# Value products of a decoder block in fp32r parts, with the value vector applied after the product

**Profile.** The page is one execution under the profiler, slowest core; times in us unless marked ns, Lnnn a source line. Parts: engine busy times, 40 slices in busy tenths (PEclk is TensorE's granted clock), DMA queues, the critical chain, the costliest instruction groups (busy, mean ns, idle before and its releaser), DMA issues.

```text
span 2430.9 us, 49988 instructions
## 1 busy us (share of the span) xinstructions
PE 2389.4 (98%) x15308; PEld 2075.0 (85%) x15308; DVE 1883.5 (77%) x4439; ACT 1501.8 (62%) x4776; POOL 1033.8 (43%) x835
## 2 busy tenths in 40 slices
PE   8999999999999999999999999999999999999996
PEld 6898888888888898888988888888898988988885
DVE  6778778778777787777877777877778778788777
ACT  4674847648376483855748557484674847648374
POOL 5461633616245162451615426154361633616331
PEclk9999999999999999999999999999999999999998
DMA  6022121321113120221201212112122121221100
GB/s 228 10 96 78 36 70 71 96 79 46 60 71 105 70 76 30 88 87 71 88 35 71 87 71 96 56 54 75 71 96 78 36 70 71 96 79 43 63 37 35
DMA packets 51333, 174.70 MB, mean 72 GB/s; under 512 B 5024, under 2 KB 5152, under 8 KB 47008
## 3 DMA queue, kind: packets, MB, share of 16 engines
q1 hardware_dynamic: 51104, 171.65, 20.1%
HBM read 138.08 MB, written 33.55 MB: 71 GB/s over the span
## 4 chain that ended last, share of the span: by engine, by line
PE 55%; issue 21%; POOL 18%; ACT 4%; DVE 2%; POOLq 1%; DMA 0%; ACTq 0%; SPq 0%; DVEq 0%
PE bank L402 10%; PE bank L404 10%; PE bank L403 10%; POOL e_buf L1130 8%; PE bank L413 7%; PE bank L424 7%; POOL c_part L1115 3%; POOL c_part L1080 3%; PE bank L446 3%; POOL yr L1135 3%; PE bank L568 2%; PE bank L494 2%; ACT e_buf L808 2%; PE bank L627 1%; ACT c_part L868 1%
## 5 line engine op out<-in xcount | busy, mean ns | idle before, releaser
L880 ACT ACTIVATE e_buf<-bank,qmin 128x64 f32<-128x64 f32 x1024 | 310.6, 326 | 147.9 <-DVE e_buf L1451 146.7
L1130 POOL TENSOR_TENSOR e_buf<-e_buf,qrden 128x512 f32<-128x512 f32 x256 | 268.8, 1053 | 225.7 <-DVE qrden L1466 220.2
L402 PE MATMUL bank<-m_part,t_part 128*128 128x256 f32 x1024 | 311.3, 304 | 4.1 <-DVE t_part L1475 1.5
L402 PE MATMUL bank<-ct_part,t_part 128*128 128x256 f32 x1024 | 307.8, 301 | 1.2
L403 PE MATMUL bank<-ct_part,t_part 128*128 128x256 f32 x1024 | 289.0, 282 | 0.0
L404 PE MATMUL bank<-ct_part,t_part 128*128 128x256 f32 x1024 | 289.0, 282 | 0.0
L403 PE MATMUL bank<-m_part,t_part 128*128 128x256 f32 x1024 | 288.9, 282 | 0.0
L404 PE MATMUL bank<-m_part,t_part 128*128 128x256 f32 x1024 | 288.5, 282 | 0.0
L1324 DVE TENSOR_TENSOR t_part<-bank,t_part 128x512 fp32r<-128x512 f32 x256 | 173.7, 689 | 127.7 <-ACT t_part L819 125.5
L1125 POOL TENSOR_TENSOR rstd<-ve,minus_half 128x2 f32<-128x2 f32 x47 | 32.5, 691 | 516.6 <-DVE ve L1365 513.9
L819 ACT ACTIVATE t_part<-bank 128x512 fp32r<-128x512 f32 x256 | 149.7, 598 | 163.6 <-PE bank L404 138.2
(11 more groups left out here) (171 smaller groups left out, 7083.9 us busy)
## 6 DMA issues: line engine op xcount, KB each, us to landing
xt_buf<-in_xt SPq DMA_DIRECT2D x64, 512.0 KB, 5.9
xa<-in_x SPq DMA_DIRECT2D x64, 512.0 KB, 4.9
raw<-in_ctxt SPq DMA_DIRECT2D x64, 512.0 KB, 3.5
raw<-in_ctx SPq DMA_DIRECT2D x62, 512.0 KB, 5.0
out<-x SPq DMA_DIRECT2D x31, 1024.0 KB, 3.9
x<-in_ctx SPq DMA_DIRECT2D x2, 512.0 KB, 7.6
x<-in_bt SPq DMA_DIRECT2D x1, 1024.0 KB, 8.7
out<-x SPq DMA_DIRECT2D x2, 512.0 KB, 3.1
```

The costliest lines, as they stand in the source:

```text
L402: mm(dst, stat(HI), mov(HI), start=first, stop=False)
L880: one = activation(e_buf[:, o + h * LD:o + (h + 1) * LD], bank("q", s)[:, h * LD:(h + 1) * LD], ACT.Exp, bias=qmin[:, s % 2, h:h + 1], sca ...
L1130: tt(v, v, qrden[:, n % 2, :].unsqueeze(2).to_broadcast([P, LH, LD]), ALU.mult).then_inc(q_norm, 1)
```

**Starting point.**

| | before |
|---|---|
| median of three runs | 2432.19 us |
| the profiled execution | 2432.66 us |
| its span | 2430.9 us |
| TensorE (PE) busy | 2389.4 us, 98% |
| VectorE (DVE) busy | 1883.5 us, 77% |
| ScalarE (ACT) busy | 1501.8 us, 62% |
| GpSimd (POOL) busy | 1033.8 us, 43% |
| value products, L424 on PE | 175.3 us, 384 instructions |
| xv, L1102 on POOL | 164.5 us, 128 instructions |
| mean granted TensorE clock | 0.996 |

**Task.**

```python
Q = xh * q_bind
K = xh * k_bind
V = xh * v_bind
scores = jnp.einsum('bthd,bshd->bhts', Q, K) * scale
attn = jnp.where(causal, jax.nn.sigmoid(scores * 4.0), 0.0)
out = jnp.einsum('bhts,bshd->bthd', attn, V)
...
x = _layernorm(x + out, axis=-1)
```

**Change tried.** TensorE now takes the value products as three fp32r products of high and low parts of the probabilities (`pp`) and of x itself (`xp`). ScalarE makes the high parts, GpSimd the low ones. GpSimd no longer multiplies x by the value vector; VectorE multiplies the product by it on the way out of PSUM into `av_out`, and GpSimd adds that to x (`x_add`), after which VectorE takes the statistics. `prob` has one buffer in place of two. The diff, cut to its core:

```diff
-        prob = sb("prob", [P, 2, 3, P])
+        prob = sb("prob", [P, 3, P])
-        xv = sb("xv", [P, 2, CT_, HD])
+        xp = sb("xp", [P, 2, CT_, HD], F32R)
+        pp = sb("pp", [P, 2, 3, P], F32R)
+        av_out = sb("av_out", [P, CT_, HD])
...
             def av(i, h):
-                pe.wait_ge(prob_ready, i * H + h + 1)
-                pe.wait_ge(xv_made, (i * H + h) * 2 + 2)
+                pe.wait_ge(pp_lo, i * H + h + 1)
+                pe.wait_ge(xp_lo, i * H + h + 1)
                 for t in range(CT_):
                     free(i, "av", h, t)
                     for s in range(t + 1):
-                        last = mm(bank("av", h, t)[:, :], prob[:, h % 2, s + t, :], xv[:, h % 2, s, :],
-                                  start=s == 0, stop=s == t)
+                        last = three(bank("av", h, t)[:, :], lambda p: pp[:, p, s + t, :],
+                                     lambda p: xp[:, p, s, :], s == 0, s == t)
...
+            def x_hi_part(i, h):
+                act.wait_ge(x_loaded[h], i * 16 + 16)
+                if h > 0:
+                    act.wait_ge(*full(i, "av", h - 1, 1))
+                activation(xp[:, HI, :, :], xa[:, :, h * HD:(h + 1) * HD], ACT.Copy).then_inc(xp_hi, 1)
+
+            def prob_hi_part(i, h):
+                act.wait_ge(prob_ready, i * H + h + 1)
+                if h > 0:
+                    act.wait_ge(*full(i, "av", h - 1, 1))
+                activation(pp[:, HI, :, :], prob[:], ACT.Copy).then_inc(pp_hi, 1)
...
-            def xv_make(i, h, tiles=range(CT_)):
...
-                for t in tiles:
-                    tt(xv[:, h % 2, t, :], xa[:, t, cols], vb[:, cols], ALU.mult).then_inc(xv_made, 1)
+            def x_lo_part(i, h):
+                pool.wait_ge(xp_hi, i * H + h + 1)
+                tt(xp[:, LO, :, :], xa[:, :, h * HD:(h + 1) * HD], xp[:, HI, :, :].bitcast(F32),
+                   ALU.subtract).then_inc(xp_lo, 1)
+
+            def prob_lo_part(i, h):
+                pool.wait_ge(pp_hi, i * H + h + 1)
+                tt(pp[:, LO, :, :], prob[:], pp[:, HI, :, :].bitcast(F32), ALU.subtract).then_inc(pp_lo, 1)
+
+            def x_add(i, h):
+
                 cols = slice(h * HD, (h + 1) * HD)
+                for t in range(CT_):
+                    pool.wait_ge(*freed(i, "av", h, t))
+                    tt(xa[:, t, cols], xa[:, t, cols], av_out[:, t, :], ALU.add).then_inc(x_added, 1)
...
             def heads(i, ffn):
+                if ffn:
+                    x_lo_part(i, 0)
+                    prob_lo_part(i, 0)
                 ct_split_lo(i, 0)
                 if ffn:
                     root(i - 1, 1)
-                    xv_make(i, 1)
...
                 for c in range(1, CH):
                     ct_split_lo(i, c)
-                for h in (2, 3) if ffn else (1, 2, 3):
-                    xv_make(i, h)
-                if ffn:
-                    root(i - 1, 2)
...
+                x_add(i, 0)
+                for h in range(1, H):
+                    x_lo_part(i, h)
+                    prob_lo_part(i, h)
+                    if h == H - 1 and ffn:
+                        root(i - 1, 2)
+                    x_add(i, h)
...
             def residual(i, h, tiles=range(CT_)):
...
                 for t in tiles:
                     dve.wait_ge(*full(i, "av", h, t))
-                    v.tensor_tensor(xa[:, t, cols], xa[:, t, cols], bank("av", h, t)[:, :],
-                                    ALU.add).then_inc(bank_free[bank_of("av", h, t)], 1)
+                    v.tensor_tensor(av_out[:, t, :], bank("av", h, t)[:, :], vb[:, cols],
+                                    ALU.mult).then_inc(bank_free[bank_of("av", h, t)], 1)

             def residual_stats(i, h):
                 for t in range(CT_):
-                    dve.wait_ge(*freed(i, "av", h, t))
+                    dve.wait_ge(x_added, (i * H + h) * CT_ + t + 1)
                     v.bn_stats(stats[:, 0, t, h, :], xa[:, t, h * HD:(h + 1) * HD]).then_inc(ln_stats[0], 1)
```

More of the change, by code:

```diff
@@ L230, in build @@
         ln_done = [sem(f"ln_done{k}") for k in range(3)]
-        x1_hi, x1_lo, xv_made = sem("x1_hi"), sem("x1_lo"), sem("xv_made")
+        x1_hi, x1_lo, x_added = sem("x1_hi"), sem("x1_lo"), sem("x_added")
+        xp_hi, xp_lo, pp_hi, pp_lo = sem("xp_hi"), sem("xp_lo"), sem("pp_hi"), sem("pp_lo")
         q_min, q_sub, q_exp = sem("q_min"), sem("q_sub"), sem("q_exp")
@@ L758, in tanh @@
                 act.wait_ge(*full(i, "qk", h))
-                activation(prob[:, h % 2, :, :].rearrange("p a t -> p (a t)"), bank("qk", h)[:, 0:3 * P], ACT.Tanh,
+                activation(prob[:].rearrange("p a t -> p (a t)"), bank("qk", h)[:, 0:3 * P], ACT.Tanh,
                            scale=2.0 * HD ** -0.5).then_inc(bank_free[bank_of("qk", h)], 1)
+            def x_hi_part(i, h):
[8 more added lines that the diff above has]
+                activation(pp[:, HI, :, :], prob[:], ACT.Copy).then_inc(pp_hi, 1)
             def c_split_hi(i, c):
@@ L950, in heads @@
                         x2t_hi_parts(i, j)
+                    x_hi_part(i, 0)
+                    prob_hi_part(i, 0)
                 ct_split_hi(i, 0)
@@ L957, in heads @@
                     tanh(0, 0)
+                    x_hi_part(0, 0)
+                    prob_hi_part(0, 0)
                 if ffn:
@@ L973, in heads @@
                 g_scale(i, 0)
+                x_hi_part(i, 1)
                 gt_copy(i, 0)
+                prob_hi_part(i, 1)
                 m_hi_part(i, 0)
@@ L983, in heads @@
                 et_hi_parts(i, 1, 2)
+                x_hi_part(i, 2)
                 et_hi_parts(i, 1, 3)
+                prob_hi_part(i, 2)
                 g_scale(i, 1)
                 tanh(i, 3)
+                x_hi_part(i, 3)
                 if not ffn:
@@ L989, in heads @@
                 gt_copy(i, 1)
+                prob_hi_part(i, 3)
                 m_hi_part(i, 1)
@@ L1091, in ct_split_lo @@
                 pool.sem_inc(raw_used, 1)
-            def xv_make(i, h, tiles=range(CT_)):
[L1094 to L1099, removed]
+            def x_lo_part(i, h):
[6 more added lines that the diff above has]
+            def x_add(i, h):
                 cols = slice(h * HD, (h + 1) * HD)
-                for t in tiles:
-                    tt(xv[:, h % 2, t, :], xa[:, t, cols], vb[:, cols], ALU.mult).then_inc(xv_made, 1)
+                for t in range(CT_):
+                    pool.wait_ge(*freed(i, "av", h, t))
+                    tt(xa[:, t, cols], xa[:, t, cols], av_out[:, t, :], ALU.add).then_inc(x_added, 1)
             def late_lo_parts():
-                pool.wait_ge(xv_made, H * CT_)
+                pool.wait_ge(x_added, H * CT_)
                 pool.wait_ge(late_hi, 1)
@@ L1138, in linear @@
                 ahead = {10: lambda: c_split_lo(nxt, 0, [0]), 11: lambda: c_split_lo(nxt, 0, [1]),
-                         13: lambda: c_split_lo(nxt, 1, [0]), 14: lambda: c_split_lo(nxt, 1, [1]),
-                         15: lambda: xv_make(nxt, 0, [0])}
+                         13: lambda: c_split_lo(nxt, 1, [0]), 14: lambda: c_split_lo(nxt, 1, [1])}
                 for s in range(3, NT_):
@@ L1152, in linear @@
                 y_root(i, 5)
-                if nxt is not None:
-                    xv_make(nxt, 0, [1])
                 y_root(i, 6)
@@ L1166, in heads @@
                     root(i - 1, 1)
-                    xv_make(i, 1)
+                else:
+                    x_lo_part(i, 0)
+                    prob_lo_part(i, 0)
                 for c in range(1, CH):
                     ct_split_lo(i, c)
-                for h in (2, 3) if ffn else (1, 2, 3):
-                    xv_make(i, h)
-                if ffn:
-                    root(i - 1, 2)
-                else:
+                x_add(i, 0)
[5 more added lines that the diff above has]
+                    x_add(i, h)
+                if not ffn:
                     late_lo_parts()
@@ L1184, in first @@
                     c_split_lo(0, c)
-                xv_make(0, 0)
             def rest(i):
@@ L1265, in probs @@
                 dve.wait_ge(*freed(i, "qk", h))
-                v.scalar_tensor_tensor(prob[:, h % 2, :, :], prob[:, h % 2, :, :], 1.0, halfmask[:], ALU.add,
+                v.scalar_tensor_tensor(prob[:], prob[:], 1.0, halfmask[:], ALU.add,
                                        ALU.mult).then_inc(prob_ready, 1)
@@ L1346, in residual @@
                 cols = slice(h * HD, (h + 1) * HD)
+                if isinstance(i, int):
+                    dve.wait_ge(vb_ready, h + 1)
+                elif h == 0:
+                    dve.wait_ge(x_added, i * H * CT_)
+                if h > 0:
+                    dve.wait_ge(x_added, (i * H + h) * CT_)
                 for t in tiles:
                     dve.wait_ge(*full(i, "av", h, t))
-                    v.tensor_tensor(xa[:, t, cols], xa[:, t, cols], bank("av", h, t)[:, :],
```

(9 more changed lines are left out.)

**Estimate beforehand.** TensorE, busy 98% of the span, was taken as the bound: a 4.0 to 4.4 us stall less 1.4 us of shorter products nets 2.5 to 2.9 us per batch, 40 to 46 us in all; 2475 us, between 2452 and 2505.

**After the run.** The kernel now needs 3.9% more time.

| | before | after |
|---|---|---|
| median | 2432.07 us (4 runs) | 2526.7 us (4 runs, 2524.84 to 2528.13) |
| ratio | | 1.0386, 95% interval 1.0368 to 1.0404 |
| span of the profiled execution | 2430.9 us | 2523.1 us |
| PE busy | 2389.4 us | 2402.0 us |
| POOL busy | 1033.8 us | 1253.7 us |

The change costs 94.6 us, 3.9%. The ratios of the experiments are to runs of the kernel before made beside them, with medians of 2433.04 and 2433.58 us.

What follows compares the result with a forecast made beforehand.

Steps and rivals of the forecast that it cites:

- the direction: Whole kernel: slower by over 0.2% was given a chance of 0.86, faster 0.10, within 0.2% 0.04.
- the stall: Behind head 0, VectorE's statistics wait for GpSimd's addition to x; TensorE goes on 4.0 to 4.4 us later per batch.
- the sum: Per batch: head 0's delay of 4.0 to 4.4 us less 1.4 us from heads 1 to 3, net 2.5 to 2.9 us.
- The shorter products: Value products on TensorE: about 2.1 us per head in place of 2.58, about 31 us less over 16 batches.
- One reading under it: GpSimd's list, head 0: the last context split is held back by ScalarE.
- The end at 1077.4 us: GpSimd's list, head 0: the last context split ends at about 1077.4 us, ahead of two additions ending near 1080.
- The clock: After the idle stretch: the granted clock may be lower for a while, which widens the range upwards; no size given.
- The gains of heads 1 to 3: TensorE's shorter products of heads 1 to 3 stand against the stall with 1.4 us per batch.
- fitting into idle time: ScalarE's and GpSimd's other additions mostly fit into idle time; head 2's split is tight, perhaps costing some tenths.

**Why the prediction was wrong.**

The prediction was 2475 us, between 2452 and 2505. Measured were 2526.7 us. It had the direction and the stall right, and the sum wrong.

**The main cause of the measured slowdown.** VectorE's list has the statistics of head 0 ahead of two operations that TensorE needs, and the statistics now wait for an addition that GpSimd's list has behind all four context splits. Each batch VectorE stood for 6.7 us at the statistics, and TensorE 4.2 us at the third context chunk. With nothing moved but this one addition, to ahead of GpSimd's third split, the kernel took 2470.7 us in place of 2526.7, so the place of the addition is worth 56 of the 94.6 us. With the fp32 products left as they were and no parts made, it took 2561.7 us: the rest of the change, which is the new place of the value vector and of the addition, one buffer for the probabilities and the new order of heads 2 and 3, costs 128 us by itself, and the fp32r products with all the work for their parts give some 35 us back.

**What held.**
- The shorter products: 2.07 us per head in place of 2.58, as forecast (0.48 us less, 31 us in all). Set on top of the new arrangement, the fp32r parts took off 35 us.
- The stall: forecast was that TensorE goes on 4.0 to 4.4 us late, with head 0's shorter product counted. Laid beside the trace of before, it went on 3.9 us late. The mechanism and the place are those forecast, and the size is just under it. (One reading under it was loose: ScalarE held back GpSimd's third split, by 6.73 us, and the last one only followed it. The end at 1077.4 us is right.)

**The step that failed** is the sum: that behind the stall everything only shifts, and that against it stand the full 1.4 us of the shorter products of heads 1 to 3. That gave 2.5 to 2.9 us per batch (its own terms give 2.6 to 3.0). Measured were 5.49 us per batch (154.65 less 149.16), 82 us over 15 batches. The first of these is 10.1 us longer than before, the others 5.2 us on average. Another 10 us of the span are ahead of the first value product (3.5 us) and in the last batch with the end. Between heads 0 and 1 the kernel lost 86 us, of which the stall is 62; over heads 1 to 3, where 23 us were to come back, it lost another 1 us. Two terms were missing and one was too large:

1. *The clock.* Beside the idle stretch the granted clock was 0.50, which is 1.2 of 2.4 GHz, for 3.4 us in nine batches and for 6.8 us in seven; context products took 0.41 us in place of 0.28, and TensorE fell back by another 1.3 us in the eighth batch and 2.3 us in the seventh. The prediction named this only as something that widens the range. In the seventh batch the clock was down already when TensorE went on:

```profile
969.50:976.20 6.70, 5.77 (x26) 5.68 (x27) 5.93 (x26) 0.45 (x2) 0.00 (x0) 0.50 0.07 10
970.43 0.58 PE L405 MATMUL bank<-ct_part,t_part 128*128 128x256 f32 x1 [4.22 <-DVE t_part L1358]
970.81 0.42 PE L406 MATMUL bank<-ct_part,t_part 128*128 128x256 f32 x1
```

   What the clock is worth by itself is less: with 16 extra products in the idle stretch it stayed at 0.995, but the time did not move (2525.5 us), as VectorE was then held and TensorE stood for the mask in its place; with VectorE's key scaling also taken out of GpSimd's way it was 2512.2 us. The Trainium skill, page "TensorE: Matmul & The Clock Gate", section "Part 1: The HAM clock gate", has the same two levels, half rate by default and after idleness; the trace agrees with 0.50 and 1.00.

2. *The gains of heads 1 to 3.* The shorter product of head 2 came through whole (13.71 to 13.21 us). That of head 1 came through by 0.15 us of 0.5; why is open. From head 3 to the next batch's head 0 the distance grew, from 100.63 to 100.89 us, where it should have shrunk to 100.1. There VectorE has little slack in the trace of before, where it is busy 5.60 of 6 us and TensorE does not wait for it:

```profile
1123.00:1129.00 6.00, 6.00 (x45) 5.60 (x44) 5.60 (x15) 4.76 (x8) 0.69 (x1) 1.00 0.76 306
```

   The change puts a wait for GpSimd's addition into VectorE's list there, and TensorE now stands for VectorE's low part of the third chunk, 0.17 us in the eighth batch and 0.51 us in the fifth:

```profile
1174.28 0.69 DVE L1395 BATCH_NORM_STATS2 stats<-xa 128x6 f32<-128x512 f32 x1 [0.28 <-POOL xa L1132]
1177.57 0.39 PE L405 MATMUL bank<-ct_part,t_part 128*128 128x256 f32 x1 [0.17 <-DVE t_part L1358]
714.04 0.39 PE L405 MATMUL bank<-ct_part,t_part 128*128 128x256 f32 x1 [0.51 <-DVE t_part L1358]
```

   With the fp32 products and no parts, the wait at these statistics was 0.86 us and the distance grew by 1.0 us. So a shorter product of TensorE bought nothing where VectorE had no slack. That this wait is the whole of it is not shown, as the change also reorders VectorE's list there and no run took the two apart.

3. *VectorE held by GpSimd's new work.* The prediction counted GpSimd's low parts as fitting into idle time. They do, for GpSimd. But with the addition early, VectorE's four key scalings took 4.02 us beside them in place of 1.14; with the scaling moved ahead, an operation on 8 elements took 2.39 us in place of 0.17, ending with GpSimd's low part. In the measured kernel the stall hides most of this, as VectorE's scaling then runs ahead of the low part. It shows in the first batch behind head 3, where a VectorE operation on 2 elements took 3.02 us beside a GpSimd instruction of 4.58 us, both ending at 94.5 us, and TensorE then stood 2.2 us. It is also what keeps the two kernels with the addition early, 2470.7 us and, with the scaling moved too, 2452.0 us, from coming nearer to the 2433 of before. The kernel before has such a hold as well, in a place where TensorE does not wait: an operation on 8 elements took 0.97 us beside the multiplications by the value vector. The Trainium skill, page "SBUF — State Buffer", section "SBUF: two separate sides", states that VectorE and GpSimd share one pair of ports under an exclusive lock, held for a whole instruction, and that VectorE takes part with two SBUF inputs or in a two-port mode. The traces agree in what they can show: the held operations are scalings from SBUF to SBUF and operations on two SBUF tensors, and they end as GpSimd's instruction does (2.39 beside 2.38 us). The port itself is not seen in a trace, nor the mode of the scaling.

What stays open: the last 18 us of the kernel with both moves (2452.0 us). In its trace 12.4 us are between heads 0 and 1, where TensorE waits 1.25 us per batch at the mask, still behind an operation held by GpSimd, 8.6 behind head 3, 4.5 ahead of the first value product and 1.0 at the end, less 9.1 us that came back between heads 1 and 3; no run took their causes apart.

**What to carry to other kernels.**

When work moves to another engine, follow the new wait in the list of the engine that takes the result: an operation that is itself urgent for nobody holds back all that stands behind it, and here one addition behind two splits too many cost 56 us. Count a stall of TensorE of some 4 us with the slower clock beside it, but ask whether another engine would have set the pace there anyway. Look at more than one batch: here the eighth was among the milder ones. And ask of added GpSimd work not only whether GpSimd is idle, but which VectorE operations with SBUF inputs it will run beside; in a list that is already tuned, each repair may only hand the hold to the next such operation.

**What the runs showed of the hardware that was not expected.**

- A VectorE product of 8 elements per partition took 2.39 us (mean 2247 ns over 16) in place of 0.17 when it started with a GpSimd subtraction of 1024 elements; a VectorE operation on 2 elements took 3.02 us in place of 0.17 beside a GpSimd instruction of 2048 elements; four scalings of 256 elements took 4.02 us in place of 1.14 across two GpSimd instructions. GpSimd's own times changed less (2.38 us in the first case, and 2.71 us in the last).
- Behind the 4.2 us stall of the eighth batch the products from 1126.11 us still took 0.28 us, as at the full clock; from about 1126.5 us on they took 0.41. In the seventh, behind a stall of the same length, the clock had fallen 1.0 us before TensorE went on, and the first products were slow already. The half clock lasted 3.4 us in nine batches and 6.8 us in seven, though the batches of the steady loop have the same instructions.
- A full clock gave nothing (2525.5 against 2526.7 us) as long as VectorE was held behind it.
